# Converting the adjacency of a two-layer graph network: one more of sixteen converts on ScalarE

## The chip, the cores and the metric

The kernel runs on one core of a Trainium2 chip. The metric is the device time of one execution in microseconds (us); the time of a kernel is the median of its runs. PE is TensorE, DVE is VectorE, ACT is ScalarE, POOL is GpSimd, SP is SyncE, which here only issues transfers.

## What is computed

Three graph attention layers over 4096 nodes with 64 channels (the first block of the network has one, the second two), all with the same adjacency matrix. For one layer, cut to what matters:

```python
wh = x @ weight_w
e = (wh @ a_src)[:, None] + (wh @ a_dst)[None, :]
e = jax.nn.leaky_relu(e, negative_slope=0.01)
scores = jnp.where(edge_index > 0, e, NEG_INF)
attention = jax.nn.softmax(scores, axis=1)
out = attention @ wh
```

`edge_index` is `adj`, 4096 x 4096 numbers of type int32, 64 MB, of which only "is it above zero" is used. A layer norm and a ReLU stand ahead of the first and of the second block.

## The kernel before, in words

**Tiling.** There are three layers (0, 1, 2). Each runs over 8 blocks of 512 rows of the output, and each block over 8 units (`g` = 0 to 7) of 512 columns of the adjacency. Blocks go in pairs: `pair` 0 to 3 and `u` 0 or 1, so that block `b` is `2 * pair + u`. Below, "block 4, unit 2" is `b` = 4, `g` = 2 of layer 0.

**A unit.** The leaky ReLU splits the exponential of a sum into one of two products, chosen by the sign of the sum. ACT makes the signs of a unit as bytes with four activations (`group_signs`, L746). DVE cuts them with the bits of the adjacency into two masks: the first (`neg_of`, L1312) waits for ACT's signs, the second (`positive`, L1292) follows. PE then multiplies both masks with the columns of `Y` (`products`, L511), 32 matmuls a unit. The signs have four slots, the masks of layer 0 four: ACT may be at most four units ahead of DVE's first mask, and DVE's masks at most four units ahead of PE.

**The adjacency in layer 0.** It comes from HBM once, in 64 pieces of 1 MB through four stages (SP, L413): piece `i` is asked for when piece `i - 4` has been converted, strictly in this order on SP's queue. The pieces alternate between the two blocks of a pair: `i // 16` is the pair, `i % 2` the block in it, and `i % 16 // 2` the unit. An even piece becomes bytes in `mask`, an odd one bytes in `oddbits`, and a join ors the odd one into `mask` (L947, or L944 where ACT made the odd one, since its bytes are 1 or -1 and must be cut to a bit). The kept `mask` serves layers 1 and 2.

**Who converts, and when.** DVE converts piece `i` (L935) in the unit that is 9 pieces earlier: in block `b`, unit `g`, it takes `i = 8 * b + g + 9`, between the first and the second mask of the unit. ACT converts (L776) in the unit 7 pieces earlier, `i = 8 * b + g + 7`, behind the signs of that unit (in block 0 ahead of them). `by_act(i)` says whose a piece is; before, ACT takes every fourth. Two pieces behind DVE's convert, a join stands in the same place: piece `i` odd is joined in the unit `8 * b + g = i - 7`. The program of each engine is written out by hand in this order; nothing is scheduled.

**What else runs in a unit.** For the block before, DVE takes the sums out of PSUM and normalises them in nine steps (`rows`, L1202 to L1237), one or two in each of units 1 to 4, and forms the next layer's input in unit 5 (`next_h`, L1250). From block 3 on, the columns `Y` of the next layer are built beside this: POOL multiplies (unit 1, L657), ACT copies the high part (unit 2, `high`, L762), DVE subtracts it (unit 4, `rest`, L1029), ACT copies the middle part (unit 5, `mid`, L767, which waits for `rest`), POOL the low part. In block 2 and later ACT also takes exponents (unit 7, `exps`, L754) that wait for a maximum that DVE forms at the end of unit 5 (L1010 to L1013). In block 0 the columns of layer 0 itself are built in this way in each unit: there ACT's `mid` of a unit waits for DVE's `rest`, L1029.

Of the kernel before, what the change touches and what calls it, by code (L numbers as in the profile page):

```python
# [71 lines left out]
AHEAD, BY_TOP, BIAS_AT_CONVERT = 9, 6, 2  # L72
# [18 lines left out]
def build(nc, x, adj, bias0, mlp_b, w, wT, a0, lT, attn, lin_b, mlp_w, u_rows, out):  # L91
# [3 lines left out]
    with ExitStack() as ctx:  # L95
# [236 lines left out]
            return i // 16, i % 2, i % 16 // 2  # L332

        def by_act(i):
            return i >= AHEAD and i % 4 == 1

        def acts_up_to(i):
            return sum(by_act(k) for k in range(i + 1))

        def wait_converted(eng, i):  # L340

            acts = acts_up_to(i)
            if by_act(i):
                eng.wait_ge(stage_read_act, acts)
            else:
                eng.wait_ge(stage_read, i + 1 - acts)
# [344 lines left out]
        def _(act):  # L691
# [122 lines left out]
            for layer in range(LAYERS):  # L814
# [27 lines left out]
                def signs_of(pair, u, layer=layer):  # L842
# [6 lines left out]
                    for g in range(NG):  # L849
                        i = b * NG + g - ACT_LATE + AHEAD  # L850
                        if at == 0 and AHEAD <= i and by_act(i):
                            convert(i)
# [594 lines left out]
```

## Time and profile before

| | us |
|---|---|
| median of 3 runs | 697.22 |
| lowest and highest | 695.57, 697.66 |
| the profiled execution | 693.92 |
| its span on the core | 692.0 |
| busy in the span: DVE, PE, ACT | 600.1, 593.0, 513.0 |

The rows below come from the profiled execution, and their times count from the start of its span. Layer 0 runs from about 33 to 262 us. A row of a timeline merges neighbouring instructions of one kind. The reported durations of neighbours overlap a little: a convert on DVE is reported with 1.22 us, but the next instruction starts 1.13 or 1.14 us after it, which is what it takes of the engine's time.

### The profile page before, as it was taken

The numbers are of one execution on the slowest core, as the hardware profiler recorded it, in microseconds if no ns is written. First come the engines' busy times: TensorE is split into PE (matmuls) and PEld (weight loads), VectorE is DVE, ScalarE is ACT, GpSimd is POOL, SyncE is SP. The second block draws the span as 40 slices with busy tenths as digits, with TensorE's granted clock in tenths as the row PEclk, the third lists the DMA queues.
The fourth block names the chain that finished last, engine by engine and source line by source line (L and its number), as shares of the span: only waits on it lengthen the run. The fifth ranks groups of instructions, "written<-read, shape, count | busy, mean of one in ns | idle before, by whom it ended". The sixth has DMA issues, their size and how long they took to land.

```text
span 692.0 us, 16459 instructions
## 1 busy us (share of the span) xinstructions
PE 593.0 (86%) x6515; PEld 564.9 (82%) x6515; DVE 600.1 (87%) x1372; ACT 513.0 (74%) x925; POOL 74.8 (11%) x79
## 2 busy tenths in 40 slices
PE   3647689978888778979999999979889999999975
PEld 2537678868788667869999999968879999999974
DVE  6899899999999987899789999988898877887672
ACT  4578899969889897648676788788666668566850
POOL 5000010121311211020011112110010000000000
PEclk9998999999999998999999999999989999999998
DMA  8984698869797400000000000000010000000000
GB/s 320 349 346 178 242 377 339 309 224 353 282 340 266 178 2 17 2 16 17 18 16 2 17 17 17 2 17 2 1 32 2 24 25 24 8 20 24 9 1 17
DMA packets 16200, 76.96 MB, mean 111 GB/s; under 512 B 3002, under 2 KB 4346, under 8 KB 7930
## 3 DMA queue, kind: packets, MB, share of 16 engines
q1 hardware_dynamic: 11776, 69.34, 26.3%
q10 hardware_dynamic: 4346, 6.56, 3.2%
q8 instruction: 52, 0.85, 0.5%
q14 instruction: 26, 0.21, 0.1%
HBM read 74.79 MB, written 1.10 MB: 110 GB/s over the span
## 4 chain that ended last, share of the span: by engine, by line
PE 52%; DVE 24%; ACT 11%; issue 7%; POOL 3%; DMA 3%; DVEq 0%; ACTq 0%; POOLq 0%
PE ps L511 47%; ACT signs L746 9%; DVE room L1312 3%; PE ps L468 3%; DVE room L1292 2%; POOL small L631 2%; DMA U<-u_rows_dram 2%; DVE S L1202 2%; DVE oddbits L935 1%; DVE mask L935 1%; DVE hn L1250 1%; DVE yf L1023 1%; DVE yf L1029 1%; PE ps L454 1%; DVE num L1216 1%
## 5 line engine op out<-in xcount | busy, mean ns | idle before, releaser
L746 ACT ACTIVATE signs<-U,vc 128x512 int8<-128x512 f32 x672 | 421.3, 710 | 15.6 <-DMA U<-u_rows_dram 6.9
L511 PE MATMUL ps<-Y,room 128*128 128x195 bf16 x4096 | 371.8, 250 | 58.3 <-DVE room L1292 30.1
L511 PEld LDWEIGHTS ps<-Y,room 128*128 128x128 fp8e4 x4096 | 354.5, 98 | 71.1 <-issue 54.5
L1312 DVE SCALAR_TENSOR_TENSOR room<-mask,signs 128x512 uint32<-128x512 uint32 x182 | 128.7, 707 | 34.3 <-issue 21.8
L1292 DVE SCALAR_TENSOR_TENSOR room<-mask,room 128x512 uint32<-128x512 uint32 x182 | 127.6, 701 | 1.0
L511 PE MATMUL ps<-room 128*128 128x195 bf16 x1024 | 95.5, 252 | 9.5 <-DVE room L1292 4.0
L511 PEld LDWEIGHTS ps<-room 128*128 128x128 fp8e4 x1024 | 89.7, 99 | 12.3 <-issue 6.0
L511 PE MATMUL ps<-Yodd,room 128*128 128x195 bf16 x1024 | 90.2, 247 | 2.0 <-DVE room L1292 2.0
L511 PEld LDWEIGHTS ps<-Yodd,room 128*128 128x128 fp8e4 x1024 | 87.4, 97 | 2.8 <-DVE room L1292 2.5
L1202 DVE TENSOR_REDUCE S<-ps 128x260 f32<-128x780 f32 (+1 forms) x54 | 44.9, 873 | 21.0 <-PE ps L511 20.7
L1141 DVE TENSOR_SCALAR signs<-U,nvc 128x512 uint8<-128x512 f32 x96 | 47.4, 494 | 0.0
L935 DVE TENSOR_SCALAR mask<-room 128x2048 uint8<-128x2048 int32 x32 | 40.3, 1259 | 0.0
L888 ACT ACTIVATE S<-S 128x256 f32<-128x256 f32 (+1 forms) x18 | 7.1, 396 | 40.5 <-DVE S L1223 37.6
L767 ACT CAST Y<-yf 128x520 bf16<-128x520 f32 x16 | 10.1, 632 | 35.1 <-DVE yf L1029 35.1
L701 ACT ACTIVATE hT<-ps 128x256 f32<-128x256 f32 (+1 forms) x27 | 9.5, 351 | 30.2 <-PE ps L454 30.0
L776 ACT ACTIVATE oddbits<-room,half_one 128x2048 int8<-128x2048 int32 x14 | 27.9, 1990 | 0.0
L657 POOL TENSOR_TENSOR yf<-Wh,bd 128x260 f32<-128x260 f32 x20 | 21.2, 1078 | 53.3 <-ACT bd L755 53.3
L629 POOL TENSOR_SCALAR small<-mv 128x4 f32<-128x4 f32 (+1 forms) x9 | 3.7, 416 | 211.7 <-DVE mv L1237 211.7
L935 DVE TENSOR_SCALAR oddbits<-room 128x2048 uint8<-128x2048 int32 x18 | 22.4, 1244 | 1.2 <-DMA room<-adj_dram 1.2
L631 POOL TENSOR_TENSOR small<-small,minus_half 128x4 f32<-128x4 f32 (+2 forms) x13 | 21.5, 1656 | 1.1
L647 POOL TENSOR_TENSOR Y<-yf,Y 128x520 bf16<-128x520 f32 x8 | 10.1, 1262 | 105.2 <-ACT Y L767 105.2
L1216 DVE SCALAR_TENSOR_TENSOR num<-mean,small,num 128x65 f32<-128x65 f32 x96 | 21.2, 280 | 0.2
(133 smaller groups left out, 402.9 us busy)
## 6 DMA issues: line engine op xcount, KB each, us to landing
room<-adj_dram SPq DMA_DIRECT2D x64, 1024.0 KB, 7.0
U<-u_rows_dram ACTq DMA_DIRECT2D x24, 256.0 KB, 3.2
X<-x_dram SPq DMA_DIRECT2D x4, 256.0 KB, 4.0
out_dram<-X SPq DMA_DIRECT2D x7, 128.0 KB, 3.0
out_dram<-X SPq DMA_DIRECT2D x2, 64.0 KB, 2.1
rhs<-mlp_w_dram ACTq DMA_DIRECT2D x2, 48.0 KB, 4.4
rhs<-w_dram SPq DMA_DIRECT2D x2, 48.0 KB, 4.4
signs<-wT_dram ACTq DMA_DIRECT2D x1, 48.0 KB, 3.4
```

The source lines that it names most:

```text
L468: last = pe.matmul(bank(k, 1 + i % 2)[:, at + cols.start:at + cols.stop], turned_h(layer, pair, u)[c, i // 2 * P:(i // 2 + 1) * P], rhs[c, ...
L511: last = pe.matmul(bank(u, i)[:, k * PARTS * E1:(k + 1) * PARTS * E1], weights(s, which, jj, i), yhat(layer, j, k), start=(j == 0 and k == ...
L631: pool.tensor_tensor(to, to, minus_half[:, 0:to.shape[1]], ALU.pow).then_inc(rstd_ready, 1)
L657: last = pool.tensor_tensor(yf[:, m % 2, :, k, :], Wh[:, t, :], wide(bd[:, k, t], E1), ALU.mult)
L746: last = act.activation(s8[:, jj * BW:(jj + 1) * BW], urow(layer, pair, u), ACT.Sign, bias=vc[:, layer % 2, j:j + 1])
L776: act.activation(to.bitcast(I8), stage(i % STAGES), ACT.Sign, bias=half_one[:, :], scale=-1.0).then_inc(stage_read_act, 1)
L935: dve.tensor_scalar(to.bitcast(U8), stage(i % STAGES), 0.0, float(BIT[u]), ALU.is_gt, ALU.mult).then_inc(stage_read, 1)
L1141: last = dve.tensor_scalar(s8[:, jj * BW:(jj + 1) * BW], urow(layer, pair, u), nvc[:, layer % 2, j:j + 1], float(BIT[0] | BIT[1]), ALU.is_ ...
L1202: last = dve.tensor_reduce(S[:, t, k, :], ps[:, u, t, k * PARTS * E1:(k + 1) * PARTS * E1].rearrange("p t (q c) -> p t c q", q=PARTS), AX. ...
L1216: last = dve.scalar_tensor_tensor(out=num[:, i, :], in0=mean[:, :], scalar=small[:, 0, i:i + 1], in1=num[:, i, :], op0=ALU.mult, op1=ALU.add)
L1292: dve.scalar_tensor_tensor(out=slot(s, 1), in0=edges(pair, g), scalar=bit, in1=slot(s, 0), op0=ALU.bitwise_and, op1=ALU.bitwise_xor).then_ ...
L1312: dve.scalar_tensor_tensor(out=slot(s, 0), in0=edges(pair, g), scalar=bit, in1=signs[:, g % TSLOTS, :], op0=ALU.bitwise_and, op1=ALU.bitwi ...
```

## The change

One line: `by_act`, which says whose a convert is, gets a fifth number of sixteen.

```diff
         def by_act(i):
-            return i >= AHEAD and i % 4 == 1
+            return i >= AHEAD and i % 16 in (1, 5, 9, 11, 13)
```

Four pieces change hands, 11, 27, 43 and 59, all odd. DVE loses their converts in unit 2 of blocks 0, 2, 4 and 6; ACT gets them in unit 4 of the same blocks. Their joins, in DVE's unit 4, become the form that cuts the byte to a bit, and now wait for ACT. What SP waits for before it asks for piece `i + 4` moves with each. PE, POOL and SP have the same instructions as before.

DVE, block 4 of layer 0, unit 2: from the block's scaling of its sums (`S`), through the join of unit 2, to the second mask of the unit (`room<-mask,room`).

```order
 L1207 TENSOR_TENSOR S<-S,ac 128x520
 L944 SCALAR_TENSOR_TENSOR mask<-oddbits,mask 128x512
-L935 TENSOR_SCALAR oddbits<-room 128x2048
 L1210 TENSOR_TENSOR num<-S 128x260
 L1292 SCALAR_TENSOR_TENSOR room<-mask,room 128x512
```

The convert of piece 43 is gone from between the join and the second mask, so the mask and all behind it can start earlier.

DVE, block 4 of layer 0, unit 4: from the first mask (`room<-mask,signs`) to the second.

```order
 L1312 SCALAR_TENSOR_TENSOR room<-mask,signs 128x512
 L1233 BN_STATS stats<-X 128x6 x4
-L947 TENSOR_TENSOR mask<-mask,oddbits 128x512
+L944 SCALAR_TENSOR_TENSOR mask<-oddbits,mask 128x512
 L1237 BN_AGGR mv<-stats 128x2 x4
 L1292 SCALAR_TENSOR_TENSOR room<-mask,room 128x512
```

The join of piece 43 stands where it stood, in its other form, and its piece now comes from ACT.

ACT, block 4 of layer 0: the signs of units 3 and 4 (`x8`), the fetch of the next block's row (`U`), the signs of unit 5 (`x4`).

```order
 L762 CAST Yodd<-yf 128x8x65
 L746 ACTIVATE signs<-U,vc 128x512 x8
+L776 ACTIVATE oddbits<-room,half_one 128x2048
 L729 DMA U<-u_rows_dram 128x512
 L746 ACTIVATE signs<-U,vc 128x512 x4
```

The convert of piece 43 stands behind the signs of unit 4, ahead of the fetch and of the signs of unit 5; `mid`, which waits for DVE's `rest`, comes behind those.

## Rows read from the trace of the kernel before

**Rows 1.** The stretch of one block, busy us by engine
```profile
core 0: us, PE busy (x) PEld busy (x) DVE busy (x) ACT busy (x) POOL busy (x), PEclk, DMA share, GB/s
163.80:192.60 28.80, 23.64 (x267) 22.27 (x265) 28.25 (x60) 25.48 (x43) 6.18 (x5) 1.00 0.79 296
```

**Rows 2.** Chain that ended last, in order of time: start, us, what
```profile
49.42 1.14 DVE oddbits L935
...
167.46 1.14 DVE oddbits L935
...
225.21 1.14 DVE oddbits L935
```

**Rows 3.** DVE's timeline, block 4: start, us, line, operation, idle before
```profile
167.38 1.22 DVE L935 TENSOR_SCALAR oddbits<-room 128x2048 uint8<-128x2048 int32 x1
168.51 0.42 DVE L1210 TENSOR_TENSOR num<-S 128x260 f32<-128x260 f32 x1
...
174.62 0.67 DVE L947 TENSOR_TENSOR mask<-mask,oddbits 128x512 uint32<-128x512 uint32 x1
...
176.07 0.69 DVE L1029 TENSOR_TENSOR yf<-yf,Yodd 128x520 f32<-128x520 f32 x1
176.69 0.68 DVE L1312 SCALAR_TENSOR_TENSOR room<-mask,signs 128x512 uint32<-128x512 uint32 x1
...
182.82 1.22 DVE L935 TENSOR_SCALAR oddbits<-room 128x2048 uint8<-128x2048 int32 x1
...
190.27 0.69 DVE L1312 SCALAR_TENSOR_TENSOR room<-mask,signs 128x512 uint32<-128x512 uint32 x1 [0.30 <-issue]
```

**Rows 4.** ACT's timeline, block 4
```profile
163.61 1.99 ACT L776 ACTIVATE oddbits<-room,half_one 128x2048 int8<-128x2048 int32 x1
165.51 0.62 ACT L762 CAST Yodd<-yf 128x520 bf16<-128x520 f32 x1
166.03 7.46 ACT L746 ACTIVATE signs<-U,vc 128x512 int8<-128x512 f32 x12
176.80 0.64 ACT L767 CAST Yodd<-yf 128x520 bf16<-128x520 f32 x1 [3.32 <-DVE yf L1029]
```

**Rows 5.** ACT's timeline, blocks 2 and 3
```profile
120.53 2.54 ACT L746 ACTIVATE signs<-U,vc 128x512 int8<-128x512 f32 x4
124.35 0.30 ACT L754 ACTIVATE bd<-vu,qln 128x4 f32<-128x4 f32 x1 [1.27 <-DVE qln L1013]
...
127.86 4.41 ACT L746 ACTIVATE signs<-U,vc 128x512 int8<-128x512 f32 x7
...
147.87 0.64 ACT L767 CAST Yodd<-yf 128x520 bf16<-128x520 f32 x1 [5.22 <-DVE yf L1029]
```

**Rows 6.** DVE's timeline, blocks 2 and 3
```profile
125.47 1.64 DVE L935 TENSOR_SCALAR oddbits<-room 128x2048 uint8<-128x2048 int32 x1
127.03 1.10 DVE L1292 SCALAR_TENSOR_TENSOR room<-mask,room 128x512 uint32<-128x512 uint32 x1
...
132.54 0.68 DVE L1312 SCALAR_TENSOR_TENSOR room<-mask,signs 128x512 uint32<-128x512 uint32 x1
```

**Rows 7.** POOL's timeline, end of block 2
```profile
124.99 2.60 POOL L657 TENSOR_TENSOR yf<-Wh,bd 128x260 f32<-128x260 f32 x2 [3.21 <-ACT bd L755]
```

**Rows 8.** DVE's timeline, block 0, units 3 and 4
```profile
56.99 0.69 DVE L1029 TENSOR_TENSOR yf<-yf,Y 128x520 f32<-128x520 f32 x1
...
57.99 0.69 DVE L1312 SCALAR_TENSOR_TENSOR room<-mask,signs 128x512 uint32<-128x512 uint32 x1
```

**Rows 9.** ACT's timeline, block 0, units 3 and 4
```profile
54.51 2.55 ACT L746 ACTIVATE signs<-U,vc 128x512 int8<-128x512 f32 x4
57.72 0.63 ACT L767 CAST Y<-yf 128x520 bf16<-128x520 f32 x1 [0.67 <-DVE yf L1029]
```

**Rows 10.** SP's transfers (L413), 100 to 240 us: issue to landing
```profile
DMA to landing us min/median/max: 4.7/6.9/8.8
```

**Rows 11.** The same line over the whole span
```profile
DMA to landing us min/median/max: 4.7/7.0/11.7
```

## The prediction

> **What bounds the kernel now.** I read the busy time by stretches first. The stretch from 163.8 to 192.6 us is one block of layer 0 by its length of 28.8 us: DVE is busy 28.25 us of it, ACT 25.48, PE 23.64 [rows 1]. So DVE sets the pace there and ACT has some 3 us to spare. The chain of waits says the same with more weight: DVE's convert of an odd piece in unit 2 stands on it, each time with 1.14 us, in block 0 (49.42), in block 2, in block 4 (167.46) and in block 6 (225.21): four of them, and they are just those that the change takes from DVE [rows 2]. Then I read the timelines of DVE and ACT side by side, since what counts is which of the two comes last at each meeting. In block 4, DVE runs without idle time from unit 2 to its `rest` (L1029, 176.07) [rows 3], while ACT, done with the signs of unit 5 at 166.03 + 7.46 = 173.49, stands idle 3.32 us until that `rest` lets its `mid` start at 176.80 [rows 4]. From there on it is ACT that is hardly idle: by 190.27, in unit 1 of block 5, DVE waits 0.30 us [rows 3]. The path is thus DVE up to `rest` and from `rest` on DVE and ACT together, at nearly the same length. A gain ahead of `rest` starts both of them earlier.
>
> **What is taken away.** Four converts on DVE. One takes 168.51 - 167.38 = 1.13 us of its time, as the next instruction starts then [rows 3]; reported are 1.22. Four are 4.5 us.
>
> **What is added.** Four converts on ACT. One takes 165.51 - 163.61 = 1.90 us [rows 4], four are 7.6 us. The joins that change their form cost 0.68 instead of 0.67 us in reports of the trace, four times nothing that counts. What an added convert costs is read at each block from the places where ACT and DVE meet.
>
> **Block 4 (and 6, which has the same pattern).** First the signs of unit 5. ACT would finish them at 173.49 + 1.90 = 175.39. DVE wants them for its first mask at 176.69 - 1.13 = 175.56 [rows 3, 4]. That is 0.17 us of slack, about what a handover takes, so perhaps some hundredths are lost. Then `mid`: DVE's `rest` would be done at 176.80 - 1.13 = 175.67, ACT is there at 175.39 less the 0.1 us by which neighbours overlap. The idle time of 3.32 us shrinks to 0.3 or 0.4 us, but `mid` and all of ACT behind it start 1.13 us earlier. Behind it nothing is added until the next even block, DVE is 1.13 us earlier too, so both reach unit 1 of block 5 earlier by 1.13 us. The join of piece 43 in DVE's unit 4 needs ACT's convert: the signs of unit 4 end 8 of the 12 activations behind 166.03, at about 171.0, the convert at 172.9; the join's turn is at 174.62 - 1.13 = 173.49 [rows 3]. It fits, by 0.6 us. Gain per block 1.1 us, twice.
>
> **Block 2.** Here nothing is built for layer 1 yet, so there is no `mid` to wait for; ACT's idle time is 1.27 us, in unit 7, ahead of the exponents at 124.35 [rows 5]. With the convert it gets there at 120.53 + 2.54 + 1.90 = 124.97, 0.62 us late, while DVE is 1.13 us early: of ACT's lead over DVE, 1.75 us are gone beyond that point. Who waits for that? The signs of unit 1 of block 3, the first three or four activations of the group at 127.86, would end at about 130.4 + 0.62 = 131.0; DVE wants them at 132.54 - 1.13 = 131.41 [rows 5, 6]. It fits by 0.4 us, and in block 3 ACT has 5.22 us idle ahead of `mid` in which the delay vanishes [rows 5]. Gain 1.13 us. One thing moves beside: POOL's two multiplications at 124.99 follow ACT's exponents [rows 7], and DVE's instructions beside them are stretched, the convert at 125.47 to 1.64 us and the mask behind it to 1.10, each by 0.42 [rows 6]. With exponents 0.62 later and DVE 1.13 earlier, two other instructions of DVE get this stretch. I take the same 0.84 us as now, so no change; the bounds are a gain of 0.84 (nothing beside them is stretched) and a loss of 0.84 (two more are). The Trainium skill, page "SBUF — State Buffer", section "Who interferes with whom", says that a DVE instruction with two inputs in SBUF contends with GpSimd's reads and that the second to issue blocks until the first is done. By that rule a mask of DVE just behind one of the multiplications would stand for most of it, and the gain of block 2 would be nearly gone (rival E); the stretches of 0.42 us that the trace shows are far from it.
>
> **Block 0.** ACT and DVE run hand in hand here: each unit's `mid` waits for `rest`. Without the convert, `rest` in unit 3 (56.99) comes at 55.86, and so does DVE's first mask of unit 4 (57.99) want to start at 56.86 [rows 8]. But ACT gets its convert right ahead of the signs of unit 4. Its `mid` of unit 3 is released by `rest` and comes 1.13 earlier, the signs of unit 4 from 54.51 to 54.51 - 1.13 + 1.90 = 55.28, and they end at 57.83 [rows 9]. With a handover of 0.1 or 0.2 us DVE's mask starts at 58.0, where it is now. ACT's next `mid` is at 55.28 + 2.45 = 57.73 against 57.72 now. Gain 0 here, within 0.1 us. The convert's price of 1.90 meets 1.13 saved and the 0.67 us idle that stood ahead of that `mid`.
>
> **The transfers.** SP asks for piece 47 when piece 43 is converted: now at about 168.6, then at 172.9, with piece 48 right behind. DVE wants piece 47 in unit 6, at 182.82 - 1.13 = 181.7 [rows 3]. That leaves 8.8 us; the landings of this stretch take 4.7 to 8.8 us, 6.9 in the median [rows 10], so the transfer stays hidden, though its spare time is nearly cut in half. It would be late only with a landing like the slowest of the whole span, 11.7 us [rows 11].
>
> **The sum.** 1.13 (block 2) + 2 x 1.13 (blocks 4 and 6) + 0 (block 0) = 3.4 us. Layers 1 and 2 only start earlier. The profiled execution of 693.92 us (span 692.0) would become 690.5; the median of the runs shown lies 3.3 us above the profiled one, and I carry the difference over to it: 697.2 - 3.4 = 693.8 us, 0.49% faster. A difference of 0.3%, about 2.1 us, is what a measurement of this kernel can tell from none.
>
> **The rivals.** *A, ACT becomes the bound in the even blocks.* Its slack at the signs of unit 5 is 0.17 us and at `mid` 0.3 to 0.4 us. If the convert behind the signs costs a handover more than the row shows (its own wait for `edges_ready`, say), each 0.1 us over that is lost in each of blocks 4 and 6, and in block 2 beyond 0.4. With 0.6 us more, that is 0.5 + 0.5 + 0.3 = 1.3 us of loss: 695.1. The idle times are short enough for it; against it, the converts that ACT has already start without a gap. *B, ACT decides throughout and the gain is absorbed*: losses of 1 us and more at each block, in the sum 2.7 us or more: 696.5 to 697.5, no change. *C, slower: the transfer comes late.* SP's queue is now held behind ACT. The point is a landing of piece 47, 31 and 63 above 8.8 us; at 8.8 + 1.13 = 9.9 us the gain is gone, and at 11.7 DVE waits 2.9 us, net 1.8 us slower in each of three blocks: 697.2 + 5.3 = 702.5. For it speaks that two pieces are now asked for together; against it that pieces are asked for in pairs behind ACT's other converts already and none landed later than 8.8 us in this stretch. *D, more than forecast*: block 0 gives its 1.13 too, or the stretch in block 2 vanishes: 4.2 to 4.5 us, 692.9. *E, POOL holds DVE up in block 2*: a mask that starts behind one of the two multiplications waits for all of it, 2.60 / 2 = 1.30 us [rows 7] in place of one stretch of 0.42: 0.9 us lost, 694.7. For it speaks that other instructions now meet; against it that the convert and the mask at 125.47 and 127.03 were stretched only.
>
> **How the numbers follow.** Forecast (gain 2.7 to 3.9) 0.54; E 0.04; A 0.19; B 0.10; C 0.06; D 0.07. Faster by over 0.3%: forecast, E, D and a third of A, 0.71; within 0.3%: the rest of A, most of B, 0.21; slower: C and a little of B, 0.08. The range of 8 in 10 reaches from D and the spread of the runs (2.1 us between lowest and highest) below to rival A and part of B above: 691.9 to 696.9.
>
> **What would show it.** In the profile after: ACT's idle ahead of `mid` (L767) falls to under 0.6 us in blocks 4 and 6 and stays about 3.2 in block 5; unit 1 of block 3 starts about 1.1 us earlier than 132.54, that of block 5 about 2.3 earlier than 190.27, and the end of layer 0 3.4 us earlier; block 0's mask of unit 4 stays at 58.0. Wrong would be: idle time of DVE ahead of the mask of unit 5 or 6 released by ACT (A, B), idle time ahead of L935 released by a transfer (C), or the four converts gone and a stretch behind them longer than before.

## The result and the profile after

| | before | after |
|---|---|---|
| median of 6 runs each | 696.39 | 691.18 |
| lowest and highest | 695.31, 698.18 | 690.25, 692.58 |
| the profiled execution | 693.92 | 692.58 |
| its span | 692.0 | 690.7 |

The ratio of after to before is 0.9916, with a 95% interval of 0.9899 to 0.9932: faster by 5.2 us between the medians, where 3.4 had been forecast, and just below the range (691.9 to 696.9). Yet the two profiled executions lie only 1.3 us apart. Such a spread has to be understood before a few us can be explained. Two executions are left out of the medians and means of the experiments below, one of 3303 us (the kernel before without POOL, first timing; it was the profiled one, so that timing has no profile here) and one of 999 us with a mean granted clock of 0.57 (six converts with the later copy, first timing).

The stretches of a block in the profile after (columns as in [rows 1]):

```profile
163.80:192.60 28.80, 25.24 (x272) 23.88 (x271) 27.38 (x59) 27.89 (x44) 7.07 (x5) 0.94 0.81 303
```

ACT is now as busy as DVE (the stretch holds one wait of DVE for POOL, of which more below). Its timeline, the `mid` copies of blocks 3 to 6 and the new converts of blocks 4 and 6, which answer to [rows 4, 5]:

```profile
148.02 0.63 ACT L767 CAST Yodd<-yf 128x520 bf16<-128x520 f32 x1 [3.58 <-DVE yf L1029]
...
171.57 1.99 ACT L776 ACTIVATE oddbits<-room,half_one 128x2048 int8<-128x2048 int32 x1
176.71 0.63 ACT L767 CAST Yodd<-yf 128x520 bf16<-128x520 f32 x1 [0.69 <-DVE yf L1029]
...
206.45 0.63 ACT L767 CAST Yodd<-yf 128x520 bf16<-128x520 f32 x1 [3.79 <-DVE yf L1029]
...
230.03 2.00 ACT L776 ACTIVATE oddbits<-room,half_one 128x2048 int8<-128x2048 int32 x1
235.17 0.63 ACT L767 CAST Yodd<-yf 128x520 bf16<-128x520 f32 x1 [0.69 <-DVE yf L1029]
```

The idle time ahead of `mid` is 0.69 us in blocks 4 and 6 and over 3 in blocks 3 and 5. The added converts stand where they were said to stand. The four DVE converts of [rows 2] are gone from the chain of waits; ACT's convert of block 0 (53.80, 1.89 us) is on it.

But the timeline of POOL, the epsilon instruction L629 of the layer norm, shows something that no row of before had:

```profile
93.90 2.21 POOL L629 TENSOR_SCALAR small<-mv 128x4 f32<-128x4 f32 x1 [77.72 <-DVE mv L1237]
...
119.77 0.47 POOL L629 TENSOR_SCALAR small<-mv 128x4 f32<-128x4 f32 x1 [22.53 <-DVE mv L1237]
...
146.99 2.82 POOL L629 TENSOR_SCALAR small<-mv 128x4 f32<-128x4 f32 x1 [18.05 <-DVE mv L1237]
```

And DVE beside the last of them:

```profile
147.29 0.69 DVE L1029 TENSOR_TENSOR yf<-yf,Yodd 128x520 f32<-128x520 f32 x1
147.90 0.69 DVE L1312 SCALAR_TENSOR_TENSOR room<-mask,signs 128x512 uint32<-128x512 uint32 x1
148.50 1.22 DVE L935 TENSOR_SCALAR mask<-room 128x2048 uint8<-128x2048 int32 x1
151.04 1.05 DVE L1250 TENSOR_SCALAR hn<-X,mv,small 128x64 f32<-128x64 f32 x1 [1.31 <-POOL small L631]
```

An instruction on 128x4 numbers takes 0.47 us or, in four of seven blocks of this execution, 2.2 to 2.8 us. It then ends only where DVE's row of instructions ends (146.99 + 2.82 = 149.8, the convert 149.7), and DVE waits 1.31 us for what follows it. I call this a lockout. It comes without the change too: of the four profiles with the old converts in blocks 2, 4 and 6 and POOL's part as it was, two have one. It makes DVE's L1250 start 4.04 us behind the start of L629 in place of 2.88, and a part of this is caught up later: against the profile before, the stretch from the first to the last mask of layer 0 is 0.8 and 1.7 us longer in the two profiles that have one.

The Trainium skill, page "SBUF — State Buffer", section "Who interferes with whom", says that DVE and GpSimd share a pair of ports as an exclusive lock, and that whoever issues first holds it for its whole instruction. The 2.82 us agree with a lock, but it outlasts one instruction: three of DVE pass (`rest`, mask, convert), of which the first starts 0.30 us after L629. The 0.47 us don't follow from it: there L629 starts at the same place, 0.28 us into a mask of DVE with two inputs, and isn't held. DVE's neighbours start at the same distances from L629 in both cases, to a few hundredths of a us, so the traces don't show what decides.

### The profile page after: what moved, and what is told of

Read it like the earlier page. It is cut to its first block, busy times and chain, and to the rows that moved or that the text cites. A ratio compares the mean times of both kernels' runs of the same rounds, so it can differ in the third digit from the quotient of the medians.

```text
span 690.7 us, 16459 instructions
## 1 busy us (share of the span) xinstructions
PE 597.5 (87%) x6515; PEld 568.1 (82%) x6515; DVE 596.1 (86%) x1368; ACT 520.6 (75%) x929; POOL 78.3 (11%) x79
## 4 chain that ended last, share of the span: by engine, by line
PE 51%; DVE 23%; ACT 14%; issue 7%; DMA 2%; POOL 2%; ACTq 0%; DVEq 0%; POOLq 0%
PE ps L511 46%; ACT signs L746 11%; PE ps L468 3%; DVE room L1312 3%; DVE room L1292 3%; DVE S L1202 2%; DMA U<-u_rows_dram 2%; ACT oddbits L776 2%; DVE yf L1029 1%; DVE num L1216 1%; PE ps L454 1%; DVE yf L1023 1%; DVE S L1207 1%; POOL small L631 1%; DVE mask L935 1%
## 5 line engine op out<-in xcount | busy, mean ns | idle before, releaser
L511 PE MATMUL ps<-Y,room 128*128 128x195 bf16 x4096 | 377.5, 253 | 50.3 <-DVE room L1292 22.9
L511 PEld LDWEIGHTS ps<-Y,room 128*128 128x128 fp8e4 x4096 | 359.1, 99 | 63.8 <-issue 46.9
L1312 DVE SCALAR_TENSOR_TENSOR room<-mask,signs 128x512 uint32<-128x512 uint32 x182 | 130.5, 717 | 33.2 <-issue 19.6
L511 PE MATMUL ps<-room 128*128 128x195 bf16 x1024 | 94.0, 250 | 9.2 <-DVE room L1292 4.0
L511 PEld LDWEIGHTS ps<-room 128*128 128x128 fp8e4 x1024 | 88.3, 98 | 12.0 <-issue 6.1
L629 POOL TENSOR_SCALAR small<-mv 128x4 f32<-128x4 f32 (+1 forms) x9 | 12.5, 1391 | 210.7 <-DVE mv L1237 210.7
L776 ACT ACTIVATE oddbits<-room,half_one 128x2048 int8<-128x2048 int32 x18 | 35.9, 1992 | 0.0
L767 ACT CAST Y<-yf 128x520 bf16<-128x520 f32 x16 | 10.1, 631 | 33.5 <-DVE yf L1029 33.5
L657 POOL TENSOR_TENSOR yf<-Wh,bd 128x260 f32<-128x260 f32 x20 | 19.5, 994 | 51.0 <-ACT bd L755 51.0
L454 PE MATMUL ps<-ident,hn 128*128 128x128 f32 x48 | 9.8, 276 | 15.3 <-DVE hn L1250 10.6
L647 POOL TENSOR_TENSOR Y<-yf,Y 128x520 bf16<-128x520 f32 x8 | 10.1, 1261 | 105.2 <-ACT Y L767 105.2
L454 PEld LDWEIGHTS ps<-ident,hn 128*128 128x128 f32 x48 | 5.4, 140 | 16.9 <-issue 16.9
```

Source lines behind the costliest of these rows:

```text
L454: last = pe.transpose(bank(k, 0)[:, i * P:(i + 1) * P], h, ident[:, :])
L511: last = pe.matmul(bank(u, i)[:, k * PARTS * E1:(k + 1) * PARTS * E1], weights(s, which, jj, i), yhat(layer, j, k), start=(j == 0 and k == ...
L657: last = pool.tensor_tensor(yf[:, m % 2, :, k, :], Wh[:, t, :], wide(bd[:, k, t], E1), ALU.mult)
L776: act.activation(to.bitcast(I8), stage(i % STAGES), ACT.Sign, bias=half_one[:, :], scale=-1.0).then_inc(stage_read_act, 1)
L1312: dve.scalar_tensor_tensor(out=slot(s, 0), in0=edges(pair, g), scalar=bit, in1=signs[:, g % TSLOTS, :], op0=ALU.bitwise_and, op1=ALU.bitwi ...
```

## The experiments

Theory 1: the change gains what the path of layer 0 gives, and the rest of the 5.2 us is the draw of the samples. Theory 2: the change also makes lockouts rarer. Theory 3: there is a gain elsewhere (block 0, or behind layer 0). For reading the profiles I compare the starts of DVE's first mask (L1312), unit by unit, with those of before. Each ratio is to the kernel before on the same chip.

**The same kernels again, and the change in parts.**

```diff
-            return i >= AHEAD and i % 16 in (1, 5, 9, 11, 13)
+            return i >= AHEAD and (i % 4 == 1 or i == 11)            # only_block_0
+            return i >= AHEAD and (i % 4 == 1 or i in (27, 43, 59))  # only_blocks_2_4_6
```

Expected of the kernel before again: 

> The kernel before, unchanged, as a second sample of itself. Theory 1 (the change gains 3.4 us in layer 0, the rest of the measured 5.2 us is the spread between executions: POOL's L629 takes 0.47 us or, shut out, 2.2 to 2.8 us, at about 1.2 us of path each, and how often is chance): ratio 1.000 within 0.003, and its profile shows L629 slow in one to four of the seven blocks, unlike the profile before, which has none. Theory 2 (the change itself alters how often POOL is shut out): L629 slow more often here than in the changed kernel.

Expected of the changed kernel again: 

> The changed kernel again. Theory 1: a ratio between 0.990 and 0.995, nearer to 0.995 (3.4 us) than the first 0.9916, and another number of slow L629 than the four of its first profile. Theory 2: again 0.9915, and fewer or as many slow L629 as before.

Expected of block 0 alone: 

> Only piece 11 (block 0) goes to ACT. By my working no gain, within 0.1 us: ratio 1.000, and DVE's mask of unit 4 of block 0 at about 58.0 as before. Theory 3 (block 0 gives a part of the missing 1.8 us in most executions, by the row fetch of block 1 that comes behind it): 0.3 to 1.8 us, ratio 0.9975 to 0.9995.

Expected of blocks 2, 4 and 6 alone: 

> Pieces 27, 43 and 59 go to ACT, piece 11 stays with DVE. By my working all the gain is here: 3 x 1.13 = 3.4 us, ratio 0.995. Under theory 2 or with an effect of the later transfers it is as good as the whole change, 0.9915 to 0.993. Under theory 3 it is worse than the whole change by 0.3 to 1.8 us.

| | ratio | interval | mean gain, us |
|---|---|---|---|
| before again | 0.9993 | 0.9978 to 1.0009 | 0.6 |
| after again | 0.9944 | 0.9926 to 0.9962 | 3.7 |
| only block 0 | 0.9999 | 0.9982 to 1.0017 | -0.1 |
| only blocks 2, 4, 6 | 0.9945 | 0.9928 to 0.9962 | 3.6 |

The first timing of the change doesn't repeat: 3.7 us now. Block 0 gives nothing, as worked out; all of it is in blocks 2, 4 and 6. In block 0 alone, DVE's mask of unit 4 (timeline of DVE) waits for the signs, in place of doing the convert:

```profile
57.79 0.69 DVE L1312 SCALAR_TENSOR_TENSOR room<-mask,signs 128x512 uint32<-128x512 uint32 x1 [1.06 <-ACT signs L746]
```

1.06 us of wait for 1.13 us of convert. The profile of blocks 2, 4, 6 has no lockout, so it can be laid on that of before: unit 2 of block 2 is 1.13 us shorter, but that of blocks 4 and 6 only 0.74 each, 2.6 us in all and not 3.4. DVE's timeline of block 4 shows where 0.3 to 0.4 went:

```profile
166.87 0.68 DVE L1292 SCALAR_TENSOR_TENSOR room<-mask,room 128x512 uint32<-128x512 uint32 x1
167.48 0.16 DVE L1212 TENSOR_SCALAR small<-num 128x4 f32<-128x4 f32 x1
167.94 0.69 DVE L1312 SCALAR_TENSOR_TENSOR room<-mask,signs 128x512 uint32<-128x512 uint32 x1 [0.30 <-ACT signs L746]
```

In the profile before, the same mask had nothing to wait for:

```profile
169.52 0.69 DVE L1312 SCALAR_TENSOR_TENSOR room<-mask,signs 128x512 uint32<-128x512 uint32 x1
```

DVE, 1.13 us early, wants the signs of unit 3 at 169.52 - 1.13 = 168.39 in the times of that profile; the first four of ACT's twelve activations of [rows 4] end at about 168.6. I had looked at the meetings behind ACT's added work (unit 5) and not at the one directly behind DVE's removed work.

The stretch by POOL's multiplications (L657, behind ACT's exponents of block 2) moved on just as weighed: against [rows 6], the convert is back at 1.22 us and two later instructions have it, with nothing gained or lost (DVE's timeline, blocks 2, 4, 6 alone):

```profile
124.63 1.22 DVE L935 TENSOR_SCALAR oddbits<-room 128x2048 uint8<-128x2048 int32 x1
125.76 0.69 DVE L1292 SCALAR_TENSOR_TENSOR room<-mask,room 128x512 uint32<-128x512 uint32 x1
126.36 1.11 DVE L1312 SCALAR_TENSOR_TENSOR room<-mask,signs 128x512 uint32<-128x512 uint32 x1
127.40 1.64 DVE L935 TENSOR_SCALAR mask<-room 128x2048 uint8<-128x2048 int32 x1
```

**The missed meeting, the lockouts, and more of the same.**

```diff
-Q_AT, EXP_AT, PRODUCT_AT, HIGH_AT, REST_AT, MID_AT, LOW_AT = 5, 7, 1, 2, 4, 5, 7
+Q_AT, EXP_AT, PRODUCT_AT, HIGH_AT, REST_AT, MID_AT, LOW_AT = 5, 7, 1, 3, 4, 5, 7   # high_at_unit_3
...
-            return i >= AHEAD and i % 16 in (1, 5, 9, 11, 13)
+            return i >= AHEAD and (i % 16 in (1, 5, 9, 11, 13) or i in (35, 51))    # six_of_sixteen
...
-                pool.tensor_scalar(to, var, EPS, None, ALU.add).then_inc(var_raised, 1)
-                pool.wait_ge(var_raised, n + 1)
-                pool.tensor_tensor(to, to, minus_half[:, 0:to.shape[1]], ALU.pow).then_inc(rstd_ready, 1)
+                pool.tensor_tensor(to, var, minus_half[:, 0:to.shape[1]], ALU.pow).then_inc(rstd_ready, 1)   # no_eps
```

Expected of the copy in unit 3: 

> The changed kernel with ACT's copy of the high part (L762, 0.52 us) behind the signs of unit 3 in place of unit 2. In the profiles after, DVE's first mask of unit 3 waits 0.30 us for ACT's signs in blocks 4 and 6, and these blocks give 0.74 us in place of my 1.13. If that wait is the cause, it disappears and blocks 4 and 6 give 1.0 to 1.13 us each, 0.6 to 0.8 us in all, 0.1% of the time; the mean of the runs may not show it, the profile does. Rival: the wait of 0.30 turns up at the signs of unit 5 in its place and nothing is gained. Layers 0 and 1 both have the later copy; no loss is expected, since `rest` is a unit later.

Expected of six converts: 

> The changed kernel with pieces 35 and 51 on ACT too, in unit 4 of blocks 3 and 5, where ACT has 5.2 and 3.2 us idle ahead of `mid`. By the working that held in block 2 and, less 0.39, in blocks 4 and 6: 0.74 to 1.13 us each, so 1.5 to 2.2 us below the changed kernel, ratio 0.991 to 0.992 to the kernel before. Rival: ACT becomes the bound, with four added converts in four blocks in a row, and the two give nothing or cost up to 1.5 us.

Expected of the kernel before without epsilon: 

> The kernel before, with the constant 1e-5 left out of the variance in the layer norms: POOL's L629 is gone, its power instruction reads the variance itself. So it can't be shut out ahead of L629, as it was in four blocks of the first profile of the changed kernel. Theory 1 (lockouts make much of the spread): 0.4 to 0.5 us less on the path only where DVE waited for POOL (block 5, 0.50 us), plus some 1.3 us for each lockout that an average execution has, so ratio 0.996 to 0.999 and a narrower spread than the 5.9 us of 23 runs of the kernel before. If the power instruction is shut out in its place: ratio 1.000 and the same spread.

Expected of the changed kernel without epsilon: 

> The changed kernel with the same constant left out. Theory 1 (the path in layer 0 gains 1.13 + 0.74 + 0.74 = 2.6 us, the rest of what was timed is chance): 2.6 us, 0.4%, below the kernel before without the constant. Theory 2 (the change gains 1 to 2 us more by fewer lockouts of POOL): then this pair, which has no L629, shows 2.6 us, while the pair with it shows 3.8 to 5.2 us. A third possibility, a further gain that has nothing to do with POOL: 3.8 to 5.2 us here too.

| | ratio | interval |
|---|---|---|
| high at unit 3 | 0.9916 | 0.9888 to 0.9945 |
| six of sixteen | 0.9878 | 0.9855 to 0.9902 |
| before, no epsilon | 0.9954 | 0.9933 to 0.9974 |
| after, no epsilon | 0.9888 | 0.9860 to 0.9915 |

With the copy in unit 3 the wait is gone, and unit 2 is 1.13 us shorter in each of blocks 2, 4 and 6. DVE's timeline of block 4, and ACT's:

```profile
167.17 0.16 DVE L1212 TENSOR_SCALAR small<-num 128x4 f32<-128x4 f32 x1
167.24 0.68 DVE L1312 SCALAR_TENSOR_TENSOR room<-mask,signs 128x512 uint32<-128x512 uint32 x1
```

```profile
164.35 2.55 ACT L746 ACTIVATE signs<-U,vc 128x512 int8<-128x512 f32 x4
166.80 0.62 ACT L762 CAST Yodd<-yf 128x520 bf16<-128x520 f32 x1
...
174.51 0.63 ACT L767 CAST Yodd<-yf 128x520 bf16<-128x520 f32 x1 [0.29 <-DVE yf L1029]
```

So that wait was the cause of the 0.39 (block 6 follows a lockout here, but the profile of the combination below has none and shows 1.14 in block 6 too), and ACT has 0.29 us left ahead of `mid`, where 0.3 to 0.4 had been worked out. The timing alone (0.9916) can't tell it from the change, whose ratios run from 0.9916 to 0.9944. Six converts gain as expected in layer 0: unit 2 is 1.11 us shorter in block 3 and 0.74 in block 5. The timing, 0.9878, is more than the 4.5 us of path give, and more than the 0.991 to 0.992 expected. Leaving out epsilon doesn't remove lockouts: POOL's power is shut out in its place, 3.6 us in place of 1.3 in block 3 of both kernels. It gains 0.46% all the same, which no run here explains, and the pair shows 4.2 us of gain between the means. Theory 1 in its pure form (2.6 us) is in doubt here.

**Without POOL.** The power of layer 0's rows leaves POOL and is replaced with a reciprocal on DVE; these two kernels leave out the square root, so their output isn't that of the reference. The diff is cut to what matters.

```diff
-                        if layer == 0 and g == FACTOR_AT and not (first and not u):
-                            row_rstd(*before(pair, u))
...
                     if layer == 0:
+                        dve.wait_ge(var_ready, QUARTERS + n + 1)
+                        dve.reciprocal(small[:, 2, t], mv[:, t, 1]).then_inc(rstd_ready, 1)
                         dve.wait_ge(rstd_ready, QUARTERS + n + 1)
```

Expected of the kernel before without POOL: 

> The kernel before, with the power that POOL takes of the variance of layer 0's rows replaced: DVE takes the reciprocal of the variance ahead of forming h (another number, so the output is another, with the same instructions behind it). POOL has no part in this chain any more and can't be shut out of it. Cost: DVE 7 reciprocals at 0.1 us; saved: the waits for POOL (0.5 us in block 5) and all lockouts. If lockouts make the spread between executions: the standard deviation of the runs falls from 1.3 to 1.5 us to under 1 us, and the ratio is 0.995 to 0.998. If the spread comes from elsewhere (the clock, the first transfers), it stays.

Expected of the changed kernel without POOL: 

> The changed kernel with the same replacement. Theory 1 (the change is worth its 2.6 us of path in layer 0, what was timed above that is chance): 2.6 us, 0.38%, below the kernel before with the replacement. Theory 2 (it is worth more, since POOL is shut out less often after the change): 2.6 us here too, but 3.7 to 5.3 us in the pair with POOL. Theory 3 (a gain outside of layer 0, or of these blocks, that has nothing to do with POOL): 3.7 us or more here too; then the two profiles must show it behind block 7.

Expected of the second timing of the pair, before: 

> The kernel before with DVE's reciprocal in place of POOL's power, again (the output is another for it). If the extra gain is the stretch behind layer 0: its profile has the end of layer 0 2.6 us later than the changed kernel with the same replacement (262.7 us for DVE's last mask) and the first mask of unit 0 of block 1 of layer 1 0.5 us or more later still; timing 3.5 us over it. If it is chance: 2.6 us over it in both.

Expected of the second timing of the pair, after: 

> The changed kernel with the same replacement, again: a spread of under 0.5 us as in the first timing (0.25 us), since it has no lockouts, and 2.6 us (chance) or 3.2 to 3.9 us (a gain behind layer 0) below the kernel before with the replacement.

| | median, us | standard deviation | ratio to before |
|---|---|---|---|
| before, no POOL | 691.49 (11) | 1.17 | 0.9960 |
| after, no POOL | 688.20 (6) | 0.25 | 0.9908 |
| before, no POOL, again | 692.92 (12) | 1.19 | 0.9977 |
| after, no POOL, again | 687.93 (6) | 0.34 | 0.9911 |

Without POOL's part the changed kernel has a deviation of 0.25 and 0.34 us, with it 0.9 to 1.4 us in three timings. So POOL's part, and with it most likely the lockouts, makes most of its spread. The kernel before keeps 1.2 us of its 1.3 to 1.7 us, where under 1 had been expected: its spread comes mostly from elsewhere. Lockouts don't make the gain: the means of this pair, 692.28 (23 runs) and 688.07 (12), lie 4.2 us apart, where the timings with POOL gave 5.3, 3.7 and 4.7 us between the means (the last is the third one, below). Theory 2 falls. The profiles count lockouts too: none, none, one and one of seven in four profiles with the old converts in blocks 2, 4 and 6, and none, none, one, one, one, two, three and four in eight with the new ones. They don't look rarer, though so few profiles can't measure how often they come.

In the two later profiles of the pair, block by block, layer 0 differs by 1.14 + 0.74 + 0.75 = 2.6 us, and by 0.25 at the end of block 0, where the signs of block 1 wait for a fetched row. That 0.25 isn't safely the change: with blocks 2, 4 and 6 alone, where block 0 is as before, the same place differs by 0.19. But the spans are 691.0 and 686.1 us, 4.9 apart. The rest, 2.4 us, lies behind the last mask of layer 0 (ahead of the first mask the changed kernel is 0.3 us later). Stretches there, with the granted clock in the third number from the right, kernel before without POOL:

```profile
260.00:264.00 4.00, 1.49 (x12) 1.11 (x10) 3.90 (x10) 4.00 (x8) 1.13 (x1) 0.53 0.29 66
264.00:268.00 4.00, 4.00 (x30) 3.50 (x29) 3.06 (x11) 4.00 (x7) 0.00 (x0) 0.62 0.00 0
...
296.00:300.00 4.00, 3.42 (x28) 3.27 (x29) 3.93 (x9) 1.41 (x3) 0.98 (x2) 0.72 0.00 0
```

The changed kernel without POOL, second profile:

```profile
260.00:264.00 4.00, 3.33 (x34) 2.92 (x34) 3.12 (x7) 4.00 (x8) 0.00 (x0) 1.00 0.00 2
264.00:268.00 4.00, 3.95 (x46) 3.94 (x47) 3.83 (x14) 3.75 (x8) 0.00 (x0) 1.00 0.02 4
...
292.00:296.00 4.00, 3.40 (x25) 3.21 (x26) 3.93 (x9) 1.41 (x3) 0.97 (x2) 0.66 0.00 0
```

Where the columns say 0.53, TensorE was nearly all the time at 1.2 GHz, where they say 1.00 at 2.4. In 264 to 268 us PE gets through 30 matmuls at 0.62 and 46 at 1.00, all the while busy. The low stretch at 260 to 268 us is missing in the second profile; the one at 296 us is there too, with the kernel's work some 4 us earlier by then. The first profile of the changed kernel without POOL has it again (0.72 and 0.86 in the same two stretches), in an equal span of 686.1 us. Such stretches move without any change: these are two profiles of the kernel before, the one ahead of the change and the third repeat (its timing is reported below), whose last masks of layer 0 start at 265.76 and 265.73 us.

```profile
264.00:268.00 4.00, 4.00 (x26) 3.48 (x25) 3.18 (x10) 4.00 (x7) 0.00 (x0) 0.54 0.00 0
300.00:304.00 4.00, 4.00 (x39) 3.84 (x37) 3.90 (x12) 3.14 (x6) 1.59 (x1) 0.77 0.01 2
```

```profile
264.00:268.00 4.00, 3.90 (x44) 3.49 (x42) 3.14 (x11) 4.00 (x7) 0.00 (x0) 1.00 0.00 0
300.00:304.00 4.00, 3.68 (x39) 3.17 (x37) 3.90 (x13) 3.50 (x6) 1.60 (x1) 1.00 0.01 2
```

From that mask to the end of the span the first takes 426.2 us and the second 424.0, with one and the same program. Two places make most of it. In the twelve profiles with POOL's part as it was, the first mask of layer 1 comes 10.7 to 11.1 us behind the last of layer 0 where the clock is below 1.00 in the 4 us behind that last mask (two of the four with the old converts, four of the eight with the new ones), and 10.1 us where it is 1.00. And the step from the 16th to the 17th mask of layer 1, some 65 us behind, takes 3.4 or 3.5 us in place of 2.7 in four of the six profiles with the old converts and in three of the eleven with the new ones; in those seven the clock is low between 32 and 36 us behind the last mask of layer 0, where it is 1.00 in nine of the other ten.

Taking the span less the start of layer 0's last mask, the six profiles with the old converts in blocks 2, 4 and 6 have 425.2 us in the mean (424.0 to 426.3), the eleven with new ones 424.3 (423.2 to 425.8). That is 1.0 us, with a deviation of about 1 us in either group: it points to a gain behind layer 0, but doesn't show it beyond doubt. Not all of it can be TensorE's clock: 0.4 us lie behind the last mask of the whole kernel, where the span ends 2.3 to 2.6 us after DVE's last instruction in five of the six and 2.0 to 2.1 us in the sixth and in all eleven, with only the output's transfer under way. And the mean granted clock of the runs without POOL hardly differs, 0.975 before and 0.977 after.

**The best version, and the last repeats.** Six converts and the later copy together.

Expected of both together: 

> Six converts of sixteen (pieces 35 and 51 too) and ACT's copy of the high part behind the signs of unit 3. Waits of DVE of 0.30 us for the signs of unit 3 in blocks 4, 5 and 6 vanish as they did with the copy alone: five blocks at 1.13, so 5.6 us of path, against 4.5 of six converts alone. Rival: in blocks 4 to 6 ACT is filled up and the 0.3 us turns up at another meeting; then it is no better than six converts alone.

Expected of its second timing: 

> Six converts of sixteen and the later copy again. In layer 0 five times 1.14 = 5.7 us of path, less what lockouts add in this execution; ratio 0.988 to 0.991, the best of all versions that compute the reference.

Expected of the changed kernel, third: 

> The changed kernel a third time. Theory 1: ratio 0.994 to 0.996, and the mean over its three timings moves toward 3.4 us or below. Theory 3: again 3.7 us or more, ratio 0.9945 or lower. In its profile the blocks without a lockout are as in the other profiles of it to a few hundredths of a us.

Expected of the kernel before, third: 

> The kernel before again, as a further sample of itself: ratio 1.000 within 0.003. If lockouts are as frequent before as after the change, its profile has one to three of seven.

| | median, us | ratio | interval |
|---|---|---|---|
| six, high at 3 | 686.43 | 0.9878 | 0.9850 to 0.9906 |
| the same again | 687.83 | 0.9906 | 0.9888 to 0.9925 |
| after, third | 690.70 | 0.9935 | 0.9914 to 0.9957 |
| before, third | 693.46 | 0.9998 | 0.9979 to 1.0017 |

In both profiles of the combination, unit 2 of blocks 2, 3, 4, 5 and 6 is 1.14 us shorter each: 5.7 us of path. ACT's `mid` has little idle time left (its timeline in the first of the two profiles, blocks 3 to 6; block 4 follows a lockout in block 3, and has 0.29 in the second):

```profile
146.57 0.64 ACT L767 CAST Yodd<-yf 128x520 bf16<-128x520 f32 x1 [0.54 <-DVE yf L1029]
...
175.16 0.64 ACT L767 CAST Yodd<-yf 128x520 bf16<-128x520 f32 x1 [0.69 <-DVE yf L1029]
...
202.86 0.64 ACT L767 CAST Yodd<-yf 128x520 bf16<-128x520 f32 x1 [0.18 <-DVE yf L1029]
...
230.66 0.64 ACT L767 CAST Yodd<-yf 128x520 bf16<-128x520 f32 x1 [0.29 <-DVE yf L1029]
```

By its path this is the fastest version that computes the reference, and by its timings it lies 0.9 to 1.2% below before; the timings can't tell it from six converts alone (0.9878). In blocks 3 to 6 a further convert of 1.90 us would not fit ahead of `mid`. Block 1, where DVE keeps its convert in unit 2, wasn't tried. The changed kernel's third timing, 0.9935, is the 3.7 us or more that theory 3 expected.

## Why the prediction was right or wrong

The direction was right, and so was the mechanism in blocks 0 and 2. Blocks 4 and 6 gave less than worked out, since one meeting was left out, and the gain as a whole was larger than the sum, since a term that was put at nothing isn't nothing.

- *Block 2, 1.13 us.* Right: 1.13 or 1.14 us in every profile, and POOL's stretch moved without a gain or a loss. Rival E didn't come: the two stretched instructions take 1.11 and 1.64 us, 0.42 more each, as two others did before.
- *Blocks 4 and 6, 1.13 us each.* Missized in the undisturbed case: 0.74. The step "first the signs of unit 5" skipped unit 3, where DVE waits 0.30 us. The rows had it: of ACT's 12 activations from 166.03 on, four end the signs of unit 3 at about 168.6, and DVE wants them at 168.39. It was rival A's kind of loss at another place. The copy in unit 3 restored 1.13. At unit 5 DVE didn't wait, as worked out, and ahead of `mid` ACT had 0.69 us idle where 0.3 to 0.4 had been expected, because `rest` came only 0.74 us earlier; with the copy in unit 3 it had 0.29.
- *Block 0, nothing.* Right to 0.1 us: 1.06 us of wait replaced the convert; alone it gave 0.9999.
- *The transfers.* Hidden, as forecast: between 100 and 240 us the landings took 4.7 to 8.5 us in the profile after, up to 10.1 in the others, and DVE waited for a piece only at its first convert, at 33 us, as before. Rival C didn't come.
- *The sum.* 3.4 us was forecast; 2.6 in the undisturbed path of layer 0 was measured, 2.9 with the 0.25 of block 0. Timed were 5.3, 3.7 and 4.7 us between the means (0.9916, 0.9944, 0.9935). The step that failed is "Layers 1 and 2 only start earlier", a term put at nothing without a reason: in the pair without POOL, 4.2 us stand between the means and 2.9 in layer 0, so some 1.3 us come from outside it. The profiles place it behind layer 0, 1.0 us in the mean of 17, partly where TensorE's clock falls at other times and 0.4 us at the very end. What in the change brings it about is open; no run here controls the clock or the end.
- *The chain.* It was read as holding the converts of four blocks in unit 2. It holds those of blocks 1, 3 and 5 too, which stay with DVE:

```profile
85.47 1.14 DVE oddbits L935
...
138.52 1.14 DVE oddbits L935
...
196.27 1.14 DVE oddbits L935
```

  Two of these, blocks 3 and 5, are what the version with six converts moves.
- *The range.* It took the spread of three runs, 2.1 us, as that of the kernel. Before spreads over 5.9 to 6.6 us in 17 to 23 runs. The profile before was of an execution with no lockout, the fastest of its session, 3.3 us under the median that the forecast was built on; lockouts (0.8 and 1.7 us) can make a part of that distance. The median of before itself came out 0.8 us lower with six runs than with three, which moved the measured time toward the lower end of the range.

## What to carry to other kernels

When work leaves an engine, look at the very next meeting of that engine with those that feed it, before the meetings behind the added work: an engine that gets early meets others that don't. Moving one small step of the feeder past the meeting (here a copy, by one unit) can give the whole gain back. And where changes of 0.5% are judged, compare several executions of each kernel stretch by stretch: two profiles lay 1.3 us apart where the medians differed by 5.2, and what lay behind the changed stretch took 424.0 to 426.3 us with one and the same program.

## What was not expected of the hardware

A POOL instruction on 128x4 numbers took 0.47 us or 2.2 to 2.8 us in the same kernel, though DVE's instructions beside it started at the same distances to a few hundredths of a us; each of the long ones cost DVE 1.3 us of wait. Three times, in one profile of six converts with the later copy, it took 1.08 us, and DVE waited for nothing. Taking POOL out of that chain brought the deviation of the changed kernel from about 1.2 us to 0.3, and the median of the kernel before down by 0.2 to 0.4%, but hardly its deviation. TensorE's granted clock fell to half (0.50 over 4 us) around the turn of the layers, at other times in each execution, and the same instructions from the last mask of layer 0 on took 424.0 to 426.3 us in the kernel before.
